# The split of x into three bf16 parts in the prologue: its 28 subtractions on VectorE instead of GpSimd

**Profile.** One profiled execution on the slowest core, in us unless ns is written; L12 is line 12 of the kernel. 1 busy time (PEld: TensorE's weight loads), 2 busy tenths in 40 slices (PEclk: granted clock), 3 DMA queues, 4 the chain that ended last, 5 costly groups with the idle time before them and its releaser, 6 DMA issues.

```text
span 8415.8 us, 220341 instructions
## 1 busy us (share of the span) xinstructions
PE 6049.0 (72%) x66486; PEld 5226.7 (62%) x66486; DVE 4514.3 (54%) x20344; ACT 3255.6 (39%) x9247; POOL 5895.8 (70%) x6108
## 2 busy tenths in 40 slices
PE   4999998888997666666666666666666656666665
PEld 4888887777886555555555555555555545556655
DVE  7777777777777333333333333333333357776677
ACT  3444444444445222222222222222222236665565
POOL 6777777777775777777777777777777755555554
PEclk7999999999998555555555555555555579898898
DMA  3222222222225444444444444444444466666665
GB/s 115 60 61 60 60 61 60 60 60 60 60 60 141 117 120 119 119 119 120 119 119 119 119 119 119 119 120 120 120 120 120 120 162 197 195 198 191 190 199 151
DMA packets 942732, 982.31 MB, mean 117 GB/s; under 512 B 295532, under 2 KB 789478, under 8 KB 942442
## 3 DMA queue, kind: packets, MB, share of 16 engines
q0 software_dynamic: 248592, 517.70, 23.6%
q1 hardware_dynamic: 353577, 294.08, 12.2%
q10 hardware_dynamic: 340530, 170.14, 7.4%
HBM read 782.42 MB, written 202.27 MB: 117 GB/s over the span
## 4 chain that ended last, share of the span: by engine, by line
POOL 48%; issue 25%; PE 11%; DVE 7%; ACT 6%; DMA 1%; DVEq 1%; POOLq 0%; ACTq 0%; SPq 0%
POOL arena L627 35%; POOL arena L639 12%; ACT arena L1107 5%; PE psum L935 4%; DVE arena L1592 2%; PE psum L805 2%; PE psum L755 2%; PE psum L923 1%; DMA arena<-in_x_dram,idx 1%; PE psum L741 1%; DVE arena L1249 1%; DVE arena L1323 1%; DVEq L1335 0%; ACT y_all L1040 0%; DVE acc L1155 0%
## 5 line engine op out<-in xcount | busy, mean ns | idle before, releaser
L627 POOL DMA_INDIRECT arena<-table,idx x4040 | 3849.1, 953 | 1717.4 <-issue 1127.9
L639 POOL DMA_INDIRECT arena<-in_x_dram,idx x1944 | 1888.3, 971 | 625.9 <-issue 604.4
L1005 ACT ACTIVATE arena<-psum 128x294 bf16<-128x294 f32 x2608 | 1086.9, 417 | 1323.4 <-PE psum L741 1190.5
L869 PE MATMUL psum<-ident,arena 128*40 128x128 f32 x3248 | 760.4, 415 | 1081.4 <-DVE arena L1249 1081.4
L1514 DVE TENSOR_TENSOR arena<-psum,arena 128x512 f32<-128x512 f32 x404 | 279.5, 692 | 2163.8 <-DMA arena<-table,idx 2151.8
L877 PE MATMUL psum<-arena 40*128 40x64 f32 x6464 | 1402.9, 408 | 0.2
L805 PE MATMUL psum<-arena,y_all 128*128 128x96 bf16 x15876 | 1390.8, 210 | 0.0
L877 PEld LDWEIGHTS psum<-arena 40*128 40x128 f32 x6464 | 1347.8, 317 | 43.9 <-ACT arena L1073 11.7
L805 PE MATMUL psum<-arena 128*128 128x96 bf16 x7938 | 1266.4, 211 | 0.0
L869 PEld LDWEIGHTS psum<-ident,arena 128*40 128x40 f32 x3248 | 437.5, 145 | 1281.5 <-issue 1129.7
L805 PEld LDWEIGHTS psum<-arena,y_all 128*128 128x128 bf16 x15876 | 1161.1, 101 | 38.0
(11 more groups left out here) (226 smaller groups left out, 8051.1 us busy)
## 6 DMA issues: line engine op xcount, KB each, us to landing
edge_rows<-arena ACTq DMA_DIRECT2D x404, 384.0 KB, 3.3
arena<-edge_rows SPq DMA_DIRECT2D x404, 384.0 KB
arena<-src_lo SPq DMA_DIRECT2D x406, 192.0 KB
arena<-table,idx POOLq DMA_INDIRECT x4040
arena<-in_x_dram,idx POOLq DMA_INDIRECT x1944
arena<-x_pad SPq DMA_DIRECT2D x162, 64.0 KB
x_part<-arena ACTq DMA_DIRECT2D x162, 64.0 KB
table<-arena SPq DMA_DIRECT2D x14, 672.0 KB, 4.9
```

The costliest lines, as they stand in the source:

```text
L627: pool.indirect_dma_start(out=place[:, s, u, :], out_offset=None, in_=table, in_offset=bass.IndirectOffsetOnAxis(idx[:, s, u:u + 1], 0)).t ...
L639: pool.indirect_dma_start(out=rows0[:, k % SLOTS0, u, :], out_offset=None, in_=x, in_offset=bass.IndirectOffsetOnAxis(idx0[:, q:q + 1], 0) ...
L869: last = nc.tensor.transpose(oh_psum(at % 2)[:, u * P:(u + 1) * P], onehot[:, at, u, :], ident[:, :])
L1005: nc.scalar.activation(cnt[:, half * HALF:(half + 1) * HALF, j * SPAN:(j + 1) * SPAN], psum[:, j % RING, 0:HALF * SPAN].rearrange("p (h d) ...
```

**Timings so far.**

| what | value |
|---|---|
| time, median of 3 runs | 8415.68 us (8413.22 to 8416.91) |
| the profiled execution's own time | 8417.6 us |
| its span | 8415.8 us |
| GpSimd busy | 5895.8 us (70%) |
| VectorE busy | 4514.3 us (54%) |
| TensorE matmul busy | 6049.0 us (72%) |
| GpSimd's last subtraction of the split ends | 90.4 us |
| GpSimd's first gather starts | 115.13 us |

**Reference program.**

```python
def _L0_gnn_ref(x, W1, b1, W2, src, dst):
    x1 = x @ W1.T + b1
    x2 = x @ W2.T
    deg = segment_sum(ones, dst)[:, None]
    agg = segment_sum(x2[src], dst)
    return (x1 - x2) * deg + agg
...
x = _layernorm(x + _L0_gnn_ref(x, W1, b1, W2, src, dst))
x = _layernorm(x + _L1_gnn_ref(x, edge_index, mlp_w1, ..., conv_b))
```

**Modification.** The 28 `tensor_tensor` subtractions leave GpSimd's program, which keeps only the loads of the blocks. VectorE issues them in three places: blocks 0 to 2 before it converts the indices of `dst`, the steps 3 to 6 between the capping of `dst` and its two reductions, and the steps 7 to 14 after `src` is done. In each step the first subtraction is of block b, and the second of block b - 1. ScalarE's program and the ring of four buffers stay as they are.

```diff
-            for b in range(NBLK + 1):
-                if b < NBLK:
-                    pool.wait_ge(s_xhi, b + 1)
-                    nc.gpsimd.tensor_tensor(x_in[b % XBUF], x_in[b % XBUF], part(0, b), ALU.subtract).then_inc(s_xr, 1)
-                if b:
-                    pool.wait_ge(s_xmid, b)
-                    nc.gpsimd.tensor_tensor(part(2, b - 1), x_in[(b - 1) % XBUF], part(1, b - 1), ALU.subtract)\
-                        .then_inc(s_split, 1)
-                    if b - 1 + XBUF < NBLK:
-                        pool.wait_ge(s_split, b)
-                        load_block(b - 1 + XBUF)
+            for b in range(XBUF, NBLK):
+                pool.wait_ge(s_split, b - XBUF + 1)
+                load_block(b)
...
             nc.vector.tensor_copy(counter, counter_i)
+            def split_x(b):
+
+                if b < NBLK:
+                    dve.wait_ge(s_xhi, b + 1)
+                    nc.vector.tensor_tensor(x_in[b % XBUF], x_in[b % XBUF], part(0, b), ALU.subtract).then_inc(s_xr, 1)
+                if b:
+                    dve.wait_ge(s_xmid, b)
+                    nc.vector.tensor_tensor(part(2, b - 1), x_in[(b - 1) % XBUF], part(1, b - 1), ALU.subtract)\
+                        .then_inc(s_split, 1)
+
+            SPLIT_FIRST = 3
+            for b in range(SPLIT_FIRST):
+                split_x(b)
...
                     chain(nc.vector.tensor_scalar(capped, dst_rel, float(N - 1), None, ALU.min))
+                    for b in range(SPLIT_FIRST, NBLK // 2):
+                        split_x(b)
                     nc.vector.tensor_reduce(gmin, dst_rel.rearrange("p (g u) -> p g u", u=UNITS), AX, ALU.min)
...
+            for b in range(NBLK // 2, NBLK + 1):
+                split_x(b)
             dve.wait_ge(s_pp, 1)
```

More of the change, by code:

```diff
@@ L595, in load_block @@
                     pool.dma_start(x_in[b % XBUF][0:left, full, :], x[lo + full * P:N, :]).then_inc(s_xin[b % XBUF], 16)
-            def part(k, b):
-                return blk(x_parts[k][:, b * BLK:(b + 1) * BLK])
             for b in range(XBUF):
                 load_block(b)
-            for b in range(NBLK + 1):
-                if b < NBLK:
-                    pool.wait_ge(s_xhi, b + 1)
-                    nc.gpsimd.tensor_tensor(x_in[b % XBUF], x_in[b % XBUF], part(0, b), ALU.subtract).then_inc(s_xr, 1)
-                if b:
-                    pool.wait_ge(s_xmid, b)
-                    nc.gpsimd.tensor_tensor(part(2, b - 1), x_in[(b - 1) % XBUF], part(1, b - 1), ALU.subtract)\
-                        .then_inc(s_split, 1)
-                    if b - 1 + XBUF < NBLK:
-                        pool.wait_ge(s_split, b)
-                        load_block(b - 1 + XBUF)
+            for b in range(XBUF, NBLK):
+                pool.wait_ge(s_split, b - XBUF + 1)
+                load_block(b)
             pool.wait_ge(s_win, 1)
@@ L1147, in _, with part @@
             nc.vector.tensor_copy(counter, counter_i)
+            def part(k, b):
+                return blk(x_parts[k][:, b * BLK:(b + 1) * BLK])
+            def split_x(b):
[9 more added lines that the diff above has]
+                split_x(b)
             loads = sum(1 for c in range(CH) if min(FULL, (c + 1) * P) > c * P) + (REST > 0)
```

**Outcome.** New time over old: 1.0041, so close to no change.

The changed kernel takes 8447.44 us (median of 5 runs, 8438.27 to 8454.54); the kernel before took 8415.68 us (median of 5 runs, 8400.80 to 8416.91). The ratio is 1.0041, with a 95% interval of 1.0026 to 1.0055: 0.4% slower. No run of the changed kernel came down to the slowest of before. The profiled execution has a span of 8436.4 us, against 8415.8 us. These two executions lie 20.6 us apart and the medians 31.8 (that of the changed kernel is its fastest run), so some 11 us of the difference stand in no trace.

The account below looks back on a forecast made before the run. The prediction took VectorE's index work in the first 115 us to set when the loops start; 43 us removed less 27 of subtractions and 12 of waits gave 4 to 5 us earlier: 8411 us, between 8402 and 8419.

Parts of the forecast that it names:

- GpSimd's subtractions stretch VectorE's casts and a small tensor_scalar: Prologue: two casts at 13.88 and 18.39 us and a tensor_scalar at 13.41 are held up exactly while GpSimd subtracts.
- about 43 us of this would go: Prologue, VectorE: about 27 us saved on the casts, 13 on the tensor_scalar, some 3 on its neighbour.
- subtractions and waits would take some 39 of it back: Prologue, VectorE: 28 added subtractions cost 27 us in all, and added waits 12.
- the loops would start 4 to 5 us earlier: End of the prologue: net gain of 43 - 27 - 12 us, 0.06% of the kernel.
- A subtraction: Prologue: each of the 28 subtractions of 896 columns moved to VectorE takes 0.98 us.
- the wait for the fifth block: Prologue: the block arrives only at 40.6 us, VectorE reaches it near 35 and idles about 6.5 us.
- everything after the prologue only shifts: The three loops and all else after the first 115 us keep their lengths and merely start earlier.
- The way to the other side that was named: Prologue's last stretch: blocks wait for late loads, VectorE stands still, loops start some 15 us later; kernel about 8431 us.

**Why the prediction was wrong.**

**The main cause.** The change makes the kernel 0.4% slower (8447.44 us against 8415.68) because it pushes VectorE's code of the third loop, which adds up the second layer's messages in 101 rounds, 29 instructions further on in VectorE's program. There the jump from the end of a round to the start of the next costs 0.50 us instead of 0.41, and the longer rounds meet TensorE's lower clock (1.2 instead of 2.4 GHz) more often: 36 of 99 rounds take over 15 us, instead of 28. Together that makes the third loop 30.8 us longer in the profiled executions, 1526.3 us instead of 1495.4. With the code of the kernel before moved by 29 idle memsets and nothing else changed, the time rises by the same 0.39% (ratio 1.0039, 1.0026 to 1.0052). With the changed kernel moved on to 256 places by idle memsets the jump is back at 0.41 us, the third loop takes 1502.1 us, and the ratio to the kernel before is 0.9994 (0.9984 to 1.0003).

**What held: the prologue.** The prediction expected 8411 us, between 8402 and 8419. It said that GpSimd's subtractions stretch VectorE's casts and a small tensor_scalar, that about 43 us of this would go, that subtractions and waits would take some 39 of it back, and that the loops would start 4 to 5 us earlier. The casts fell from 13.88 and 18.39 us to 2.86 and 2.49, the tensor_scalar from 13.41 to 0.28. A subtraction takes 1.09 us (1.01 from one to the next; 0.98 was said), the wait for the fifth block 5.83 us (6.5 was said). The first gather starts 5.4 us earlier. The Trainium skill, page SBUF — State Buffer, section "SBUF: two separate sides", says that VectorE and GpSimd share one pair of ports, which one of them holds for a whole instruction while the other waits. The trace agrees that the one waits for the other: a 128x128 tensor_scalar that takes 0.28 us alone lasted 13.41 us until GpSimd's last subtraction had ended. It waited through seven of GpSimd's subtractions, one behind the other, and not through one.

**The step that failed** is the half sentence "everything after the prologue only shifts". It put a change of the three loops at nothing. The first loop and the second bear that out: 2486.6 us against 2488.6, and 4039.0 against 4041.1. The third does not: it became 30.8 us longer, though none of its instructions was touched. The prediction counted instructions by what they do and when they run, and not by where they move the code behind them.

**The way to the other side that was named**, the last blocks waiting for late loads so that the loops start some 15 us later, did not come about: VectorE's two waits in that stretch for ScalarE's rounding were 1.53 and 1.32 us long. The kernel did become slower, but not in that way.

**The size.** The jump alone is worth 99 x 0.09 = 9 us; with the 5.4 us that the prologue gained, the kernel would have become some 4 us slower, 0.05%. What makes it 30 us is the clock. With the loops of the kernel before beginning at their old places and three memsets ahead of the jump, 0.12 us more at each jump (12 us in all) raised the kernel's median by 27.6 us (ratio 1.0029, 1.0017 to 1.0042), with 41 rounds over 15 us and a granted clock of 0.84 instead of 0.89 in the third loop. So the amplification is shown. How the length of a round decides whether the clock falls in it is not: the rounds in which it falls and those in which it does not show the same idle stretch of TensorE. What the traces show is an order: the longest series in which every second round is slowed holds three or four slowed rounds in the three kernels with a jump of 0.41 us, and 9 to 16 in the five with 0.50 us or more. So no fixed price of a microsecond can be read from this loop.

**What stays open** is why the jump is slower at some places. At 0 and 256 places from the old one it costs 0.41 us, at 29 and 32 it costs 0.50 and at 64 0.51; nothing is known of other places.

**What to carry to other kernels.**

Instructions added ahead of a loop move its code, and a loop that runs 101 times with the jump on its path can lose more by that than the change gains: compare the loops that the diff does not touch, stage by stage, before a loss is looked for in the changed lines. The control is cheap: as many idle instructions put into the old kernel tell the place from the work, and idle instructions put into the new one can bring the old place back. Where a loop's rounds are partly at the lower clock, as here, a tenth of a microsecond in a round cost two to four times its sum; no run shows that factor for another loop. So count the rounds at either level before a saving or a cost in such a loop is multiplied out.

**What the runs showed of the hardware that was not expected.**

The same loop end on VectorE has two costs, 0.41 us and 0.50 to 0.51, by the place of the code alone; each kernel keeps one of them through all its rounds. No instruction is fetched anew for each jump: the rows of the two queues that bring instructions to the engines count 14 and 20 packets for the whole run of the changed kernel (14 and 19 before), against 101 rounds, and in the third loop from 6,900 to 8,300 us neither queue has a packet:

```profile
q8 instruction: 14, 0.23, 0.0%
q14 instruction: 20, 0.16, 0.0%
```

The Trainium skill, page Runtime: NRT & Kernel Launch, section "Instruction fetch mechanics", says that a jump to code outside of the two blocks of 256 instructions that an engine holds makes it fetch that block first. By the packets counted here that is not what happens at these jumps; that 256 places bring the shorter jump back would fit blocks of that length, but no run here shows it. A length of 128 would fit as well: in the changed kernel with 227 memsets more, VectorE stands still for 0.39 and 0.32 us within the two groups of memsets, at two instructions that lie 128 apart in the built program:

```profile
4.05 0.79 DVE L1138 MEMSET wd_t<- 128x1 f32 x50
5.23 1.72 DVE L1138 MEMSET wd_t<- 128x1 f32 x60 [0.39 <-issue]
...
34.83 0.70 DVE L1182 MEMSET w_t<- 128x1 f32 x46
35.85 2.04 DVE L1182 MEMSET w_t<- 128x1 f32 x71 [0.32 <-issue]
```
